# Convolution attention: values in four column quarters, softmax sums on TensorE, and taps in two halves

## The diff under test

The values become 32 columns wide, and four chunks (eight rows, an "octet") fill the four column quarters of one bank. The sums come from further matmuls with a one-hot column of ones, added up over the two key tiles and the four octets of an image in a bank of its own. The context is turned once per octet, at the end of odd iterations, copied by ScalarE, and scaled by VectorE in two halves one period later, after the sums are turned and inverted. The taps are added up in two column halves, which VectorE adds. Normalisation, projection and the final addition move to other iterations; the query staging tiles keep two slots in place of four; the maxima's transpose shares a bank with the context's. Values move behind the last two score rows, in even iterations only.

```diff
                 def keys_values(b):
                     pe.wait_ge(xn_ready, b + 1)
-                    for n, t in enumerate((4, 0, 1, 2, 3, 5, 6, 7, 8)):
-                        di, dj = divmod(t, 3)
-                        last = pe.matmul(out[:, di == 0:, dj == 0:], tap_w[:, t, :],
...
+                    halves = ((4, 0, 1, 2, 7), (5, 3, 6, 8))
+                    for n in range(len(halves[0])):
+                        for part, taps in enumerate(halves):
+                            if n == len(taps):
+                                continue
+                            t = taps[n]
+                            di, dj = divmod(t, 3)
+                            out = front[KV * part:KV * (part + 1), 0:L].rearrange("p (i j) -> p i j", j=SIDE // 2)
+                            last = pe.matmul(out[:, di == 0:, dj == 0:], tap_w[:, t, :],
...
-                def values(b, slot, i):
+                def values(b, slot, o):
...
                     for lt in range(LT):
-                        for c in range(CHUNKS_PER_PAIR):
-                            last = pe.matmul(o_bank[HALF * c:HALF * (c + 1), :], v_ones[:, slot, lt, :],
-                                             probsT[:, i % 2, c, lt, :], start=(lt == 0), stop=(lt == LT - 1))
+                        for cc in range(OCTET_CHUNKS):
+                            i, c = divmod(cc, CHUNKS_PER_PAIR)
+                            pe.matmul(o_bank[QUAD * cc:QUAD * (cc + 1), :], v_rows[:, slot, lt, :],
+                                      probsT[:, (2 * o + i) % 4, c, lt, :], start=(lt == 0), stop=(lt == LT - 1))
+                    for lt in range(LT):
+                        for cc in range(OCTET_CHUNKS):
+                            i, c = divmod(cc, CHUNKS_PER_PAIR)
+                            last = pe.matmul(sum_bank[QUAD * cc:QUAD * (cc + 1), :], ones_at[:, o, :],
+                                             probsT[:, (2 * o + i) % 4, c, lt, :], start=(o == 0 and lt == 0),
+                                             stop=(o == OCTETS - 1 and lt == LT - 1), skip_group_check=True)
                     last.then_inc(o_full, 1)
...
+                def turn_sums(b):
+                    pe.wait_ge(sums_out, b + 1)
+                    pe.wait_ge(c_out, OCTETS * (b + 1))
+                    for n in range(4):
+                        last = pe.transpose(c_bank[:, n, :], sumT[:, n * P:(n + 1) * P], ident[:])
+                    last.then_inc(sums_turned, 1)
...   TensorE's period
-                        turned = pair(b, slot, i - 2)
-                        if has(turned[0]):
-                            turn_context(*turned)
...
-                        summed = pair(b, slot, i - 1)
-                        if has(summed[0]):
-                            values(*summed)
                         if has(scored[0]):
                             scores(*scored, 2)
                             scores(*scored, 3)
+                        if i % 2 == 0 and has(summed[0]):
+                            values(*summed)
                         if i == 1 and has(new):
                             keys_values(new)
...
                         if i == 3 and has(b - 1):
+                            project(b - 1, 0)
+                        if i == 5 and has(b - 1):
                             project(b - 1, 1)
-                        if i == PAIRS - 1 and has(b):
-                            project(b, 0)
+                        if i % 2 and has(summed[0]):
+                            c_bank_free(b, i)
+                            turn_context(*summed)
+                        if i == 2 and has(b - 1):
+                            c_bank_free(b, i)
+                            turn_sums(b - 1)
...   ScalarE
+                def evacuate_turned(b, slot, o):
+
+                    act.wait_ge(c_full, octet_no(b, o) + 1)
+                    wait(act, scaled, 2 * b - (o < OCTETS // 2))
+                    rows = slice(2 * PAIR_ROWS * CT * o, 2 * PAIR_ROWS * CT * (o + 1))
+                    act.activation(raw[:, rows, :].rearrange("p (c n) d -> p n c d", c=OCTET_CHUNKS),
+                                   c_bank[:].rearrange("p n (c d) -> p n c d", d=KD), ACT.Copy).then_inc(c_out, 1)
...   VectorE
+                def scale(b, k):
+                    dve.wait_ge(c_out, OCTETS * (b + 1))
+                    wait(dve, out_full, 2 * (b - 1) + k + 1)
+                    part = slice(ROWS * k, ROWS * (k + 1))
+                    dve.tensor_tensor(context[:, part, :], raw[:, part, :],
+                                      rsum[:, part].unsqueeze(2).to_broadcast([P, ROWS, KD]), ALU.mult
+                                      ).then_inc(scaled, 1)
...   VectorE's period
-                        turned = pair(b, slot, i - 2)
-                        if has(turned[0]):
-                            normalise(*turned)
                         turning = pair(b, slot, i + LEAD - 1)
                         if has(turning[0]):
                             max_low(*turning)
+                        if i == 3 and has(b - 1):
+                            scale(b - 1, 0)
...
-                        if i == 1 and has(new):
-                            group_norm(new)
...
+                        if i == 0 and has(new):
+                            group_norm(new)
+                        if i == 2 and has(b - 1):
+                            invert_sums(b - 1)
                         if i == 3 and has(b - 1):
+                            scale(b - 1, 1)
+                            add_output(b - 1, 0)
+                        if i == 5 and has(b - 1):
                             add_output(b - 1, 1)
...
-                        if i == PAIRS - 1 and has(b):
-                            add_output(b, 0)
```

More of the change, by code:

```diff
@@ L27 @@
 SHIFTED = STACK + 2
+KV = 2 * KD
 Q_CHUNKS = 4
@@ L33 @@
 COLS = 512
-HALF = 64
+OCTETS = PAIRS // 2
+OCTET_CHUNKS = 2 * CHUNKS_PER_PAIR
+QUAD = P // OCTET_CHUNKS
+Q_SLOTS = 2
 I32 = mybir.dt.int32
@@ L113, in conv_attention @@
         tap_scale = sb("tap_scale", [P, 2, TAPS])
-        kv_w = sb("kv_w", [P, P])
-        tap_w = sb("tap_w", [P, TAPS, P])
-        kv_bias = sb("kv_bias", [P, 1])
+        kv_w = sb("kv_w", [P, KV])
+        tap_w = sb("tap_w", [P, TAPS, KV])
+        kv_bias = sb("kv_bias", [KV, 1])
         xn = sb("xn", [P, SIDE, SIDE])
@@ L125, in conv_attention @@
         grs = sb("grs", [P, 1])
-        kv = sb("kv", [P, 2, L])
-        k_high = sb("k_high", [P, L], F32R)
+        kv = sb("kv", [KV, 2, L])
         k_stack = sb("k_stack", [SHIFTED, 2, L], F32R)
-        v_ones = sb("v_ones", [P, 2, LT, HALF])
-        q_high = sb("q_high", [P, ROWS // 4, CP], F32R)
-        q_low = sb("q_low", [P, ROWS // 4, CP], F32R)
+        v_rows = sb("v_rows", [P, 2, LT, KD])
+        ones_at = sb("ones_at", [P, OCTETS, QUAD])
+        q_high = sb("q_high", [P, Q_SLOTS, 2, CP], F32R)
+        q_low = sb("q_low", [P, Q_SLOTS, 2, CP], F32R)
         q_stack = sb("q_stack", [SHIFTED, ROWS, CP], F32R)
@@ L138, in conv_attention @@
         max_rows = sb("max_rows", [MAXES, 2, 2, P], F32R)
-        probsT = sb("probsT", [P, 2, CHUNKS_PER_PAIR, LT, COLS])
+        probsT = sb("probsT", [P, 4, CHUNKS_PER_PAIR, LT, COLS])
         ctxT = sb("ctxT", [P, 2, COLS])
-        rsum = sb("rsum", [P, 2, 4, 2])
-        context = sb("context", [P, ROWS, CT, KD])
+        sumT = sb("sumT", [P, COLS])
+        rsum = sb("rsum", [P, ROWS * CT])
+        raw = sb("raw", [P, ROWS * CT, KD])
+        context = sb("context", [P, ROWS * CT, KD])
         s_bank = [ps(f"s_bank{i}", [P, CT, L]) for i in range(2)]
@@ L148, in conv_attention @@
         front = ps("front", [P, COLS])
-        m_bank = ps("m_bank", [P, P])
+        sum_bank = ps("sum_bank", [P, COLS])
+        m_bank = c_bank[:, 0, :]
         weights_in = sem("weights_in")
@@ L182, in conv_attention @@
         kv_full = sem("kv_full")
+        kv_half = sem("kv_half")
         kv_ready = sem("kv_ready")
@@ L201, in conv_attention @@
         ctxT_full = sem("ctxT_full")
+        sums_out = sem("sums_out")
         c_full = sem("c_full")
+        c_out = sem("c_out")
+        sums_turned = sem("sums_turned")
         rsum_ready = sem("rsum_ready")
-        ctx_done = sem("ctx_done")
+        scaled = sem("scaled")
         out_full = sem("out_full")
@@ L240, in pair, with octet, octet_no @@
             return b, slot, i
+        def octet(b, slot, i):
+            return (b, slot, i // 2 - 1) if i >= 2 else (b - 1, 1 - slot, OCTETS - 1)
+        def octet_no(b, o):
+            return OCTETS * b + o
         def pair_no(b, i):
@@ L276, in values_in @@
                     for t in range(LT):
-                        sp.dma_start(v_ones[:, slot, t, 0:KD],
-                                     kv[STACK + 16 * t:STACK + 16 * (t + 1), slot, :]).then_inc(v_in, 16)
+                        sp.dma_start(v_rows[:, slot, t, :],
```

(131 more changed lines are left out.)

21 lines of the change are left out of this document (8 added, 13 removed).

## What the kernel has to compute

```python
q = einsum('bchw,oc->bohw', x, qW)                      # x is group-normalised
q = q.reshape(B, NUM_HEADS, -1, KEY_DIM)                # KEY_DIM 32
k = einsum('bchw,oc->bohw', bn(dw_conv(x, kdwW, 2)), kW)
v = einsum('bchw,oc->bohw', bn(dw_conv(x, vdwW, 2)), vW)
k = k.reshape(B, KEY_DIM, -1); v = v.reshape(B, -1, KEY_DIM)   # 256 keys
attn = softmax(einsum('bnqd,bdl->bnql', q, k) / HEAD_DIM ** 0.5)
ctx = einsum('bnql,bld->bnqd', attn, v).reshape(B, NUM_HEADS * KEY_DIM, px, px)
x = x + einsum('bchw,oc->bohw', ctx, oW)
```

## Baseline

| | |
|---|---|
| median of 3 runs | 2143.37 us (2137.41 to 2143.76) |
| profiled execution | 2144.75 us, span 2143.0 us |
| granted TensorE clock, mean | 0.968 |
| busy, whole span | PE 1956.6, DVE 1374.1, ACT 988.3, POOL 1027.0 us |
| busy in 500 to 558 us | PE 57.27, DVE 41.10, ACT 30.24, POOL 13.29 of 58.00 us |

### Profiler output for the unedited kernel

The page is one execution under the profiler, slowest core; times in us unless marked ns, Lnnn a source line. Parts: engine busy times, 40 slices in busy tenths (PEclk is TensorE's granted clock), DMA queues, the critical chain, the costliest instruction groups (busy, mean ns, idle before and its releaser), DMA issues. The chain is left out here.

```text
span 2143.0 us, 44335 instructions
## 1 busy us (share of the span) xinstructions
PE 1956.6 (91%) x11636; PEld 1462.2 (68%) x11636; DVE 1374.1 (64%) x3923; ACT 988.3 (46%) x2194; POOL 1027.0 (48%) x1367
## 2 busy tenths in 40 slices
PE   3999999999999998899899899897199999999997
PEld 2666666666656664566566566565199999999997
DVE  3767676767676665778878888886444444444443
ACT  0555455555555554444344444442055555555554
POOL 1212112112121121445555555465678888788887
PEclk8999999999999999999999999999599999999999
DMA  5323222223222232201111111111245544444444
GB/s 196 76 62 74 64 61 70 67 61 74 62 70 66 61 75 66 65 27 45 36 40 37 42 39 40 43 38 51 65 59 66 66 63 64 62 66 64 63 64 52
DMA packets 175423, 131.90 MB, mean 62 GB/s; under 512 B 33437, under 2 KB 164933, under 8 KB 175301
## 3 DMA queue, kind: packets, MB, share of 16 engines
q0 software_dynamic: 55808, 52.50, 15.2%
q1 hardware_dynamic: 118341, 77.16, 13.8%
q10 hardware_dynamic: 1152, 0.54, 0.1%
HBM read 31.47 MB, written 46.71 MB: 36 GB/s over the span
## 5 line engine op out<-in xcount | busy, mean ns | idle before, releaser
L1664 POOL DMA_INDIRECT out<-f_y,f_rows x272 | 423.8, 1558 | 45.7 <-POOL f_waited L1662 41.9
L447 DVE TENSOR_REDUCE neg_max<-s_bank 128x2 f32<-128x512 f32 x512 | 329.5, 686 | 133.1 <-PE s_bank L715 131.0
L1727 DVE SCALAR_TENSOR_TENSOR f_hidden<-f_silu,f_rows,f_h_bank 128x341 f32<-128x341 f32 x272 | 155.4, 571 | 306.9 <-ACT f_silu L1696 306.9
L567 ACT ACTIVATE probsT<-st_bank 128x512 f32<-128x512 f32 x512 | 276.6, 593 | 133.3 <-PE st_bank L733 133.0
L1096 POOL DMA_INDIRECT routed<-a_rows,a_target_idx x256 | 252.4, 986 | 68.8 <-issue 68.8
L335 POOL TENSOR_TENSOR waited<-nothing 128x1 int32<-128x1 int32 x64 | 12.0, 188 | 514.8 <-DVE q_low L436 514.8
L1473 PE MATMUL a_score_bank<-t_eT,t_gT 128*128 128x512 f32 x512 | 255.3, 623 | 1.2 <-DVE a_val L1140 1.2
L745 PE MATMUL o_bank<-probsT,v_ones 128*64 128x512 f32 x1024 | 248.0, 605 | 0.0
L1775 PE MATMUL f_y_bank<-w,f_hiddenT 114*128 (+1 forms) x1632 | 230.7, 277 | 1.3 <-ACT f_hiddenT L1688 1.3
L715 PEld LDWEIGHTS s_bank<-k_stack,q_stack 96*128 96x128 f32 x1024 | 141.9, 193 | 113.3 <-issue 93.4
L733 PE MATMUL st_bank<-q_stack,k_stack 98*128 98x512 f32 x512 | 214.3, 485 | 0.5 <-ACT probsT L567 0.5
(11 more groups left out here) (210 smaller groups left out, 3586.7 us busy)
## 6 DMA issues: line engine op xcount, KB each, us to landing
q_stack<-q_high SPq DMA_DIRECT2D x512, 64.0 KB, 2.3
f_rows<-routed SPq DMA_DIRECT2D x272, 66.0 KB, 2.0
q_stack<-q_low POOLq DMA_DIRECT2D x256, 64.0 KB, 2.6
out<-X SPq DMA_DIRECT2D x16, 512.0 KB, 3.2
X<-in_x SPq DMA_DIRECT2D x1, 6144.0 KB, 22.1
out<-f_y,f_rows POOLq DMA_INDIRECT x272, 3.4
q_stack<-max_rows SPq DMA_DIRECT2D x256, 4.0 KB
routed<-a_rows,a_target_idx POOLq DMA_INDIRECT x256, 2.3
```

The costliest lines, as they stand in the source:

```text
L447: dve.tensor_reduce(neg_max[:, i % 2, CT * j:CT * (j + 1)], s_bank[h % 2][:], AX_X, ALU.max, negate=True).then_inc(max_ready, 1)
L567: act.activation(probsT[:, i % 2, c, lt, :], st_bank[lt][:], ACT.Exp).then_inc(exp_done, 1)
L1664: pool.indirect_dma_start(out=out, out_offset=bass.IndirectOffsetOnAxis(ap=rows[:, i, TOKEN:TOKEN + 1].bitcast(I32), axis=0), in_=y[:, i, ...
```

## A guess before measuring

TensorE was taken as the bound of the convolution stage, busy 57.27 of 58 us. Roughly 72 us of added waits against 35 us gained over 16 images gave 2180 us, range 2105 to 2235.

## Measured

The kernel now needs 8.5% more time.

The changed kernel takes 2325.23 us (median, 2314.93 to 2329.16), against 2142.63 us before: a ratio of 1.0851, 95% interval 1.0833 to 1.0869. It is slower by about 183 us. Its profiled execution has a span of 2323.7 us.

What follows compares the result with a forecast made beforehand.

Steps and rivals of the forecast that it cites:

- the column quarters run four at a time: Values in the convolution stage: 32 passes per eight rows, sums included, take about 3.6 us against 3.9 us.
- the taps in two halves: Taps in the convolution stage: two halves of 64 columns run side by side, about 2.2 us per image instead of 4.00.
- the transposes cost more at the end of the odd iterations: Transposes fall from eight groups to five, but are paid in full there instead of lying in a waiting stretch; no separate size.
- TensorE would wait for VectorE in the odd iterations: Odd iterations without values no longer hide VectorE's work: up to 5.4 us per image, 86 us, of which roughly 72 expected.
- the fourth score row: In four iterations it waits about 0.45 us for VectorE's row maxima, 1.8 us.
- the scaled context: Scaling half the context before the third maxima holds the first projection back by about 1.1 us.
- the channel statistics: Two of 0.68 us on VectorE, no longer hidden, delay iteration 7 by 1.5 to 2 us.
- The net term: Whole convolution stage: roughly 72 us of added waits against 35 us gained over 16 images.
- The rival: Rival to the experiments' theory: matmuls of 32 columns, twice as many, cost the time or lower the clock; no chance given.

## Looking back

### Why the prediction was wrong

The prediction said slower, 2180 us, 2105 to 2235; the kernel takes 2325.23 us. The main cause of the loss is the order of TensorE's work. The change takes the values out of the odd iterations, where they had covered VectorE's row maxima, statistics and normalisation; TensorE waits there, and its clock falls to half behind the waits. With the sum matmuls alone moved back into the odd iterations the kernel took 2174.68 us, 150 us less, with every matmul of the change still in it.

- That the column quarters run four at a time, so that values with sums cost no more than before: right. Sixteen matmuls take 1.92 us where eight took 1.94 us.
- That the taps in two halves fall from 4.00 to about 2.2 us: right at the full clock, where they take 2.34 us. In the changed kernel itself they fell into a stretch at half clock and took 3.94 us, so their gain was lost.
- That the transposes cost more at the end of the odd iterations than where they stood: no run isolates this term. The next matmuls start 0.36 us after four transposes do, before as after (503.96 to 504.32 us, 509.50 to 509.86 us).
- That TensorE would wait for VectorE in the odd iterations, at the places named (the fourth score row, the scaled context, the channel statistics): right in kind. The scaling took 1.20 us, and it and the statistics ended waits of up to 0.9 us. The waits named add up to 5.2 to 5.7 us per image and not to 5.4 us at most, which changes little. I put the net loss at 72 us of waits less 35 us of savings, 37 us. With the waits filled by matmuls that nothing uses, so that they stayed as long but the clock did not fall, the kernel took 2229.14 us, 87 us over before; 67 us of this lie between the first and the last taps, 17 us behind them. The net term was sized at less than half of the 87 us.
- What made it larger, as far as is known: I did not count that the sums wait too (inverted sums, 0.69 us before the maxima are turned), nor the end of the stage. From the last taps to the first scores of the causal attention the trace shows 843.2 - 757.5 = 85.7 us before and 1024.5 - 922.4 = 102.1 us after, 16 us once. That the last image's projection now comes a period later is the likely reason; no run isolates it.
- The step that failed is a term that was missing: a waiting TensorE was priced by the wait alone, at an unchanged clock. Filling the waits with matmuls that nothing uses brought the clock of 500 to 750 us from 0.86 back to 1.00 and the time down by 96 us, from 2325.23 to 2229.14 us. This is the larger half of the loss, and it alone puts the time outside the range: 2229.14 us lie within it. The clock falls three times per image, behind idle times of at most 0.9 us each. The Trainium skill describes such a case (TensorE: Matmul & The Clock Gate, A second HAM failure mode: psum-queue depth-cycling): frequent short idling between groups of matmuls can make the clock swing between its levels. This trace agrees.
- The rival, that the narrow matmuls themselves are slow or lower the clock, does not hold: they stand unchanged in the kernel with filled waits and in the one with the sum matmuls moved, both with a clock of 1.00. The order alone, tried in the kernel before by moving its values behind the last score rows, cost 82 us at a clock of 0.99, without one narrow matmul. Whether narrow matmuls make the clock of a waiting TensorE more ready to fall stays open.

So of 183 us, 96 are the clock, 54 more come back when the sums cover the waits (2229.14 to 2174.68 us), and some 32 are left. Of these the trace of the kernel with the sums moved places about half before the last taps (772.8 us, against 757.5 us before) and half between them and the next stage (100.4 against 85.7 us).

### What to carry to other kernels

In a fixed order, a long matmul group is also the cover of another engine's chain: before moving it, list what that engine does meanwhile and where its result is waited for. Price a new wait of a TensorE that was busy throughout with the granted clock as well, and read the clock in short stretches behind each wait. If filler matmuls that nothing uses make the kernel faster while the waits stay as long and the clock rises, as here by 96 us, the clock was the cost. A better use of the array (here 1.66 us per image in the taps at the full clock) is worth little if work moved with it opens gaps three times per image.

### What the runs showed that was not expected

- In the changed kernel idle times of 0.69 and then 0.89 us, of 0.82 us, and of 0.66 us were followed by 3.4 to 10.2 us at 1.2 GHz (533.3 to 543.5 us the longest). The work that fell into them took 3.64 us in place of 1.92 us.
- The same idle time does not always end in a fall. With only the values moved in the kernel before, idle times of 0.72 and 0.28 us came in the same iteration of twelve images, and the clock fell behind them in two. With an unused VectorE addition put in as well, 0.72 and 1.31 us in one iteration came with a fall in all twelve, while a single idle time of 1.07 us in the same image did not.
- Waits shorter than a matmul's recorded length don't show as idle: with only the values moved, two score rows lasted 1.10 us instead of 0.74 us at the full clock, all of it counted as busy. The visible waits on maxima came to 10.0 us while the kernel lost 82 us, so a busy share of 96% (240.40 of 250 us) hid most of it.
